# A graph layer on one core: x turned uncentred, its deviation applied in ScalarE's copies, attention biases added behind the turn

## The chip, the cores and the metric

One core of one Trainium2 chip. The metric is the device time of one launch in microseconds (us). Instructions are named by their line in the kernel before; PE is TensorE, PEld its weight loads, DVE is VectorE, ACT is ScalarE, POOL is GpSimd, SP is SyncE.

## What is computed

`x` is (128, 768) float32: 128 nodes. Cut to what matters:

```
xn = layernorm(x)                                   # (x - mean) / sqrt(var + 1e-5)
h  = elu(gat_layer(xn, W1, 8 heads of 768))         # 4096 edges, softmax over the edges of a node
g  = gat_layer(h, W2 (6144 x 768), 1 head)
q, k, v = xn @ qkv_w.T + qkv_b                      # 12 heads of 64
m  = (relu features of q, k) . v / den, then @ proj_w.T + proj_b
x  = x + g + m
x  = x + ffn(layernorm(x))                          # 768 -> 48 -> gelu -> 768
```

`gat_layer` is `hh = x @ W`; two scores per node and head (dot products of hh with a_src and a_dst); a leaky relu of their sum for each edge, a softmax over the sources of each node; the weighted sum of hh; a bias.

## The kernel before, in words

**Weights.** Nearly all the work is 120 *steps*: each takes 128 rows x 768 columns of a weight matrix (384 KB) and adds its product with 128 rows of the turned activations to a PSUM bank pair `acc`. The steps stand in groups of six: `ORDER = h0 q k h1 v h2 h3 h4 h5 l0 h6 l1 h7 l2 ... l7 out` (h: a head of layer 1, l: an eighth of layer 2), so step 0 to 5 is h0, 6 to 11 q, 12 to 17 k, 24 to 29 v, 114 to 119 out. SP loads the weights in that order into 12 buffers `raw` (L286), and a load waits until its buffer is free.

**Split and whole steps.** A split step is made of three products of rounded parts, to keep float32 accuracy: ACT rounds the weights to `w_hi` (L352), DVE takes the rest as `w_lo` (L542), and PE multiplies hi by hi, lo by hi, hi by lo (six matmuls of 384 columns, L765). A whole step (those in the tuple `WHOLE`) multiplies the raw float32 weights with the turned float32 x: nothing for ACT and DVE, two matmuls of 384 columns, each shown as two records.

**Order.** Each engine runs one loop over the 120 steps, written out by hand: at iteration i, PE does step i, ACT rounds step i + 6 (`LEAD_HI`), DVE subtracts for step i + 5 (`LEAD_LO`). Everything else is hung on iterations: `HEAD_AT`, `BESIDE_AT`, `TAIL_AT` give for each stage of a head's attention the distance from the last step of its group (for head 0, the heads 1 to 7, and layer 2), `PAIR_STARTS` the steps at which pairs of attention heads begin. Each engine runs its instructions in program order, so a wait holds up all that stands behind it on that engine.

**The start.** x comes in two halves (SP, ACT). PE runs ten matmuls of no use, `keep_warm` (L688, 20 records, each waits for nothing but the identity, so it begins when POOL's `ident` is ready). DVE takes the statistics (L518 to L501), POOL the power (L333), DVE writes xn (L525) in three pieces of 1, 2 and 3 blocks of 128 columns (`PIECES`), PE turns them (L698; the third only behind step 0), ACT copies them to `xT` (L363) and rounds them to `xT_hi` (L365), DVE subtracts `xT_lo` (L534). DVE also builds one-hot matrices of the edges in eight instructions `hot_run` (L509), five before xT_lo and three behind; 32 small matmuls (L776) count the edges from them, behind step 4 (`COUNT_AT`), with one matmul (L852) that sums `w_sum`, which DVE reduces from `w_in` (L537). `w_in` (144 KB) is loaded by ACT's queue at the start.

**Biases.** The five bias rows (q, k, v, proj, b2) are loaded behind load 6, rounded by ACT at iteration 2 (L439) and by DVE at 4 (L567), and added by two matmuls (L733) with a selecting matrix `pick` (built by POOL, L315 and L339) at the end of q, k and v and at the start of out.

**Taking results.** ACT copies an h group out of PSUM (L375), and q and k (L451); PE turns q and k in six blocks (L682), ACT copies them to `qkT` in two halves (L456); v is copied in two (L462). The attention output is turned the same way and rounded by one ACT copy (L467) and one DVE subtraction (L658). Scores of a head are two DVE dots (L573) in one stage; SP loads the vectors of the next head (`vecs`, 768 KB, L305) only when both are done.

Of the kernel before, what the change touches and what calls it, by code (L numbers as in the profile page):

```python
# [13 lines left out]
P = 128  # L14
D = 768
HEADS = 8
# [41 lines left out]
WHOLE = (0, 1, 2, 3, 4, 28, 41, 46, 63)  # L58
# [4 lines left out]
WARM_START = 10  # L63
# [43 lines left out]
def build_gps_layer(nc, x, src, dst, w1, w2, qkv, proj, vectors, b1, rows, pm, w_in, b_in, w_out, out):  # L107
    ctx = ExitStack()
    with ctx:
# [40 lines left out]
        pick = sb("pick", [P, 4, P], F32R)  # L150
# [15 lines left out]
        rstd = sb("rstd", [P, 1])  # L166
# [18 lines left out]
        xn = hf  # L185
# [28 lines left out]
        xn_ready, var_ready, pick_ready = sem("xn_ready"), sem("var_ready"), sem("pick_ready")  # L214
# [53 lines left out]
        def _(sp):  # L268
            sp.dma_start(x_sb[:, 0:HALF], x[:, 0:HALF]).then_inc(x_landed, 16)
            sp.dma_start(ends[:, 0, :], src).then_inc(edges_landed, 16)  # L270
# [4 lines left out]
            for u in range(LOADS):  # L275
# [37 lines left out]
        def _(pool):  # L313
            def pick_row(r):
                nc.gpsimd.tensor_scalar(pick[:, r, :], ones[:, :], ident[:, r:r + 1], ident[:, LOW + r:LOW + r + 1],  # L315
                                        ALU.mult, ALU.add).then_inc(pick_ready, 1)

# [11 lines left out]
            for r in range(2):  # L329
                pick_row(r)  # L330
            for n in range(2):
                pool.wait_ge(var_ready, n + 1)
                nc.gpsimd.tensor_tensor(rstd[:, :], vpe[:, :], minus_half[:, :], ALU.pow).then_inc(rstd_ready, 1)  # L333
                if n == 0:
                    for r in range(2, 4):
                        pick_row(r)
                    pool.wait_ge(pick_ready, 4)

                    nc.gpsimd.tensor_scalar(pick[:, 3, :], pick[:, 3, :].bitcast(F32), ident[:, ROWS - 1:ROWS],  # L339
# [6 lines left out]
        def _(act):  # L346
# [9 lines left out]
            act.dma_start(w_in_sb[:, :, :], w_in).then_inc(w_in_landed, 16)  # L356
# [3 lines left out]
            for k, (t0, t1) in enumerate(PIECES):  # L360
                act.wait_ge(xT_psum, k + 1)
                piece = small[:, 0:P] if k == 0 else wk[:, k - 1, 0:(t1 - t0) * P]
                nc.scalar.copy(xT[:, t0:t1, :].rearrange("p t n -> p (t n)"), piece).then_inc(xT_f_ready, 1)  # L363
# [6 lines left out]
            def take(c):  # L370
# [4 lines left out]
                nc.scalar.copy(halves(h[:, c % 2, :]), blocks(acc[BANK[g]])).then_inc(h_ready, 1)  # L375
# [34 lines left out]
            def elu_exp(c):  # L410
                act.wait_ge(y_ready, c + 1)
                if c:
                    act.wait_ge(elu_ready, c)
                nc.scalar.activation(et[:, :], yt[:, :], ACT.Exp, bias=minus_one[:, 0:1], scale=1.0).then_inc(elu_exp_ready, 1)  # L414

            def hidden_hi(c):
                act.wait_ge(elu_ready, c + 1)
                nc.scalar.activation(hid_hi[:, c * TB:(c + 1) * TB, :].rearrange("p t n -> p (t n)"), hf[:, :],
                                     ACT.Identity, bias=minus_one[:, 0:1], scale=1.0).then_inc(hid_hi_done, 1)
# [16 lines left out]
            for i in range(len(STEPS)):  # L436
# [9 lines left out]
                for n, g in enumerate((G_Q, G_K)):  # L446
                    if i == LAST[g] + QK_TAKE:
# [3 lines left out]
                        nc.scalar.copy(halves(qk[:, :]), blocks(acc[BANK[g]])).then_inc(qkv_ready, 1)  # L451
                    if i == LAST[g] + QK_TURNED:
                        act.wait_ge(qkT_psum, n + 1)
                        act.wait_ge(count_psum, 1)
                        for a in range(2):
                            last = nc.scalar.copy(qkT[:, 3 * a:3 * a + 3, n, :],  # L456
                                                  wk[:, a, 0:HALF].rearrange("p (t n) -> p t n", t=3))
                        last.then_inc(qkT_ready, 1)
                if i == LAST[G_V] + V_TAKE:
                    act.wait_ge(step_done, LAST[G_V] + 1)  # L460
                    for a in range(2):
                        last = nc.scalar.copy(v1[:, a * 6:a * 6 + 6, 0:MD],  # L462
                                              acc[BANK[G_V]][:, a, 0:HALF].rearrange("p (h d) -> p h d", d=MD))
# [25 lines left out]
        def _(dve):  # L489
# [45 lines left out]

# [409 lines left out]
```

## Time and profile before

| | us |
|---|---|
| median of 3 runs | 181.55 (181.3 to 181.78) |
| the profiled execution, its own time | 182.44 |
| its span, first to last instruction | 180.7 |
| PE busy | 174.6 (97%) |
| DVE busy | 159.3 (88%) |
| ACT busy | 143.3 (79%) |
| POOL busy | 6.9 (4%) |

The profile shows one execution. The end of a matmul is modelled, so an always busy PE can still hold short waits; how far apart matmuls start says more. In the timeline a row stands for several instructions of one kind: start, length, engine, line, operation, result and operands, count, and in brackets the idle time before it with what ended it.

### The profile page before, as it was taken

The page shows a single profiled execution, that of the slowest core. Times are in us where ns is not written, and L with a number is a line of the kernel's source. Part 1 is how long each engine was busy: PE and PEld are TensorE (multiplying, and loading weights), DVE is VectorE, ACT ScalarE, POOL GpSimd, SP SyncE. Part 2 cuts the span into 40 slices and gives each one's busy share as a digit, 9 for nine tenths or more (in the row PEclk, how much of TensorE's full clock was granted, in tenths as well). Part 3 has the DMA queues.
Part 4 walks back from the last instruction along what each step waited for, and adds up shares of the span by engine and source line. Part 5 has one row for each costly group of instructions (what it writes and reads, how often), then busy time and mean ns, then how long its engine had stood idle before and what let it go on. Part 6 is the DMA issues. An engine that isn't in the chain of part 4 may idle for free.

```text
span 180.7 us, 3048 instructions
## 1 busy us (share of the span) xinstructions
PE 174.6 (97%) x1051; PEld 160.6 (89%) x1051; DVE 159.3 (88%) x266; ACT 143.3 (79%) x252; POOL 6.9 (4%) x18
## 2 busy tenths in 40 slices
PE   6899999999999999999999999999999999999992
PEld 6667999999989987989989799999999999999770
DVE  3869997995999999999996999999999899999361
ACT  3149958987799986798988979997999999874531
POOL 7500000010000000000000000000000000000010
PEclk9999999999999999999999999999999999999999
DMA  5999999999999799999998299989998999930002
GB/s 149 300 407 405 404 364 374 401 409 397 401 408 400 256 322 388 367 367 304 397 380 332 72 352 393 318 282 331 336 317 286 344 376 407 390 121 0 0 0 87
DMA packets 20178, 55.75 MB, mean 309 GB/s; under 512 B 2778, under 2 KB 3642, under 8 KB 20164
## 3 DMA queue, kind: packets, MB, share of 16 engines
q1 hardware_dynamic: 19588, 55.02, 83.4%
q10 hardware_dynamic: 576, 0.56, 1.0%
q8 instruction: 8, 0.13, 0.3%
q14 instruction: 6, 0.05, 0.1%
HBM read 55.17 MB, written 0.39 MB: 308 GB/s over the span
## 4 chain that ended last, share of the span: by engine, by line
PE 93%; DVE 2%; DMA 2%; ACT 0%; issue 0%; POOL 0%; DVEq 0%
PE acc L765 72%; PE wk L805 6%; PE wk L815 4%; PE small L829 3%; DMA x_sb<-in_x_dram 2%; PE small L838 1%; PE wk L682 1%; PE small L776 1%; PE acc L733 1%; PE small L891 1%; PE plane L797 1%; DVE hf L666 1%; PE wk L698 1%; PE plane L793 1%; PE acc L902 1%; PE acc L877 0%
## 5 line engine op out<-in xcount | busy, mean ns | idle before, releaser
L542 DVE TENSOR_TENSOR w_lo<-raw,w_hi 128x768 fp32r<-128x768 f32 x111 | 100.7, 951 | 3.5 <-ACT w_hi L352 3.3
L352 ACT CAST w_hi<-raw 128x768 fp32r<-128x768 f32 x111 | 90.9, 853 | 7.3 <-DMA raw<-in_qkv_dram 2.3
L765 PE MATMUL acc<-w_hi,xT_hi 128*128 128x384 f32 x114 | 32.0, 362 | 0.0
L765 PE MATMUL acc<-w_hi,xT_lo 128*128 128x384 f32 x114 | 29.2, 336 | 0.0
L765 PE MATMUL acc<-w_lo,xT_hi 128*128 128x384 f32 x114 | 29.1, 335 | 0.0
L765 PE MATMUL acc<-w_hi,hid_hi 128*128 128x384 f32 x96 | 25.7, 348 | 0.0
L765 PE MATMUL acc<-w_lo,hid_hi 128*128 128x384 f32 x96 | 24.5, 335 | 0.0
L765 PE MATMUL acc<-w_hi,hid_lo 128*128 128x384 f32 x96 | 24.4, 335 | 0.0
L765 PEld LDWEIGHTS acc<-w_hi,xT_hi 128*128 128x128 f32 x114 | 19.4, 189 | 2.3 <-issue 1.0
L765 PEld LDWEIGHTS acc<-w_hi,xT_lo 128*128 128x128 f32 x114 | 20.6, 188 | 0.0
L765 PEld LDWEIGHTS acc<-w_lo,xT_hi 128*128 128x128 f32 x114 | 20.6, 188 | 0.0
L573 DVE CUSTOM_DVE_ANT_0 dump<-h,vecs 128x768 f32<-128x768 f32 x18 | 17.2, 957 | 2.4 <-issue 1.3
L765 PEld LDWEIGHTS acc<-w_hi,hid_lo 128*128 128x128 f32 x96 | 17.4, 188 | 0.0
L765 PEld LDWEIGHTS acc<-w_lo,hid_hi 128*128 128x128 f32 x96 | 17.3, 188 | 0.0
L765 PEld LDWEIGHTS acc<-w_hi,hid_hi 128*128 128x128 f32 x96 | 16.4, 189 | 0.8 <-issue 0.7
L765 PE MATMUL acc<-raw,xT 128*128 128x384 f32 x36 | 14.2, 534 | 0.0
L406 ACT ACTIVATE yt<-wk,b_sb 128x128 f32<-128x128 f32 x48 | 13.4, 397 | 0.0
L805 PE MATMUL wk<-attT,h 128*128 128x128 f32 x96 | 12.0, 275 | 0.0
L805 PEld LDWEIGHTS wk<-attT,h 128*128 128x128 f32 x96 | 11.8, 191 | 0.0
L765 PEld LDWEIGHTS acc<-raw,xT 128*128 128x128 f32 x36 | 6.9, 205 | 4.1 <-issue 0.9
L375 ACT COPY h<-acc 128x768 f32<-128x768 f32 x9 | 7.2, 802 | 1.2 <-PE acc L765 1.2
L414 ACT ACTIVATE et<-yt,columns 128x768 f32<-128x768 f32 x8 | 8.0, 1001 | 0.0
(122 smaller groups left out, 186.6 us busy)
## 6 DMA issues: line engine op xcount, KB each, us to landing
raw<-in_w_dram SPq DMA_DIRECT2D x96, 384.0 KB, 6.9
raw<-in_qkv_dram SPq DMA_DIRECT2D x18, 384.0 KB, 9.0
vecs<-in_vectors_dram SPq DMA_DIRECT2D x9, 768.0 KB, 6.3
raw<-in_proj_dram SPq DMA_DIRECT2D x6, 384.0 KB, 5.7
x_sb<-in_x_dram SPq DMA_DIRECT2D x1, 192.0 KB, 3.1
x_sb<-in_x_dram ACTq DMA_DIRECT2D x1, 192.0 KB, 3.3
out_dram<-yt ACTq DMA_DIRECT2D x1, 192.0 KB, 1.9
out_dram<-yt SPq DMA_DIRECT2D x1, 192.0 KB, 2.3
```

Source lines behind the costliest of these rows:

```text
L352: nc.scalar.copy(w_hi[:, n % PARTS, :], raw_of(s)).then_inc(hi_done, 1)
L375: nc.scalar.copy(halves(h[:, c % 2, :]), blocks(acc[BANK[g]])).then_inc(h_ready, 1)
L406: last = nc.scalar.activation(yt[:, t * P:(t + 1) * P], block(wk, t), ACT.Identity, bias=b1_sb[:, c, t:t + 1], scale=1.0)
L414: nc.scalar.activation(et[:, :], yt[:, :], ACT.Exp, bias=minus_one[:, 0:1], scale=1.0).then_inc(elu_exp_ready, 1)
L542: nc.vector.tensor_tensor(w_lo[:, n % PARTS, :], raw_of(s), w_hi[:, n % PARTS, :].bitcast(F32), ALU.subtract).then_inc(lo_done, 1)
L573: return nc.vector.tensor_tensor_reduce(out=dump[:, :], in0=h[:, c % 2, :], in1=vecs[:, a, :], scale=1.0, scalar=0.0, op0=ALU.mult, op1=AL ...
L666: nc.vector.tensor_tensor(hf[:, c0:c1], acc[BANK[G_OUT]][:, a, 0:c1 - c0], x_sb[:, c0:c1], ALU.add).then_inc(res_ready, 1)
L682: last = nc.tensor.transpose(block(wk, t), tile[:, t * P:(t + 1) * P], ident[:, :])
L765: last = nc.tensor.matmul(bank[:, a, 0:c1 - c0], left, right[:, c0:c1], start=opens and k == 0, stop=closes and k == len(passes) - 1)
L805: last = nc.tensor.matmul(block(wk, t), h[:, c % 2, cols], attT[:, :], start=True, stop=True)
L815: last = nc.tensor.matmul(wk[:, h, m * MF:(m + 1) * MF], pm_sb[rows_, m * P:(m + 1) * P], qkT[rows_, t, :, :].rearrange("p a n -> p (a n)" ...
L829: last = nc.tensor.matmul(small[:, h * P:(h + 1) * P], feats[:, h, k_at:k_at + P], feats[:, h, q_at:q_at + P], start=(m == 0), stop=(m == 1))
```

## The change

- The warm-up matmuls (12 in place of 10) use `ones` for both operands and wait for `ones` alone. Then PE turns x itself, three blocks as each half lands; then the rows of the q, k and v biases (3 x 768, loaded by ACT's queue in the place of w_in) in six small turns; three more warm-up matmuls; and last the mean as a row. ACT copies the turned x and the turned biases; DVE subtracts the mean's row from the turned x (3 pieces). `rstd` is left out there: ACT applies it as a scale when it copies h, q, k and v out of PSUM.
- q and k get their biases as ACT's per-partition bias behind the turn (six instructions each in place of two); v's bias is added to the turned attention output (six ACT and six DVE instructions in place of one each). The matmuls of `add_rows` stay for out alone; POOL builds one pick matrix, behind rstd. Loading and rounding the rows moves to load 48 and iterations 60 and 61.
- `w_in` is loaded behind load 14 by SP and reduced at iteration 13; its matmul goes to step 15 and its copy to iteration 17. The dst ends stay; the src ends are loaded behind load 0.
- Steps 4, 41, 46 and 63 become split, steps 38, 47, 48, 60 and 64 whole. The edge count stands behind step 3, four hot runs before xT_lo and four behind.
- The second dot of a head is a stage of its own (head 0 and layer 2); some stages, pairs and loads move by an iteration or more. Two biases of -1 are immediates.

The diff, cut to its core:

```diff
-WHOLE = (0, 1, 2, 3, 4, 28, 41, 46, 63)
+WHOLE = (0, 1, 2, 3, 28, 38, 47, 48, 60, 64)
-WARM_START = 10
+WARM_START, WARM_BEFORE_MEAN = 12, 3
-STAGES = ("take scores row add_scores maximum exponent normalise "
+STAGES = ("take scores more_scores row add_scores maximum exponent normalise "
-HEAD_AT = dict(zip(STAGES, (1, 13, 17, 17, 16, 19, 17, 20, 22, 21, 24, 25, 26, 27, 29, 32)))
-BESIDE_AT = dict(zip(STAGES, (1, 2, 7, 7, 8, 8, 9, 10, 12, 11, 13, 14, 15, 16, 19, 21)))
-TAIL_AT = dict(zip(STAGES, (0, 1, 2, 1, 2, 3, 6, 5, 5, 5)))
+HEAD_AT = dict(zip(STAGES, (2, 13, 14, 17, 16, 16, 19, 17, 20, 23, 22, 24, 25, 26, 27, 29, 31)))
+BESIDE_AT = dict(zip(STAGES, (1, 2, 2, 7, 7, 8, 8, 9, 10, 12, 12, 13, 14, 15, 16, 19, 21)))
+TAIL_AT = dict(zip(STAGES, (0, 1, 1, 2, 1, 3, 3, 6, 5, 6, 5)))
-QK_TAKE, QK_TURN, QK_TURNED, V_TAKE = 0, 2, 2, 3
-PAIR_STARTS = (32, 45, 51, 57, 64, 70)
+QK_TAKE, QK_TURN, QK_TURNED, V_TAKE = 0, 2, 2, 2
+PAIR_STARTS = (32, 45, 51, 58, 64, 69)
-AO_TURN, AO_HI, AO_LO = (PAIR_STARTS[-1] + k for k in (12, 12, 13))
+AO_TURN, AO_HI, AO_LO = (PAIR_STARTS[-1] + k for k in (11, 12, 13))
-HOT_BEFORE_LO, HOT_BEHIND_LO = 5, 3
+HOT_BEFORE_LO, HOT_BEHIND_LO = 4, 4
-COUNT_AT, COUNTED_AT, SCALED_AT = 4, 10, 17
+COUNT_AT, COUNTED_AT, SCALED_AT = 3, 10, 18
-ROWS_AFTER, SMALLS_AFTER, VECS_AFTER, FIRST_VECS_AFTER = 6, 18, 13, 16
-ROW_SPLIT_AT, LOW_ROWS_AT = 2, 4
+ROWS_AFTER, SMALLS_AFTER, VECS_AFTER, FIRST_VECS_AFTER = 48, 23, 12, 18
+ROW_SPLIT_AT, LOW_ROWS_AT = 60, 61
+W_IN_AFTER, SUM_AT = 14, 13
...
-            act.dma_start(w_in_sb[:, :, :], w_in).then_inc(w_in_landed, 16)
+            act.dma_start(dump[0:3, :], rows[0:3]).then_inc(att_bias_landed, 16)
...
-            for k, (t0, t1) in enumerate(PIECES):
-                act.wait_ge(xT_psum, k + 1)
...
+            for a in range(2):
+                act.wait_ge(xT_psum, a + 1)
+                nc.scalar.copy(x_turned[:, a * HALF:(a + 1) * HALF], wk[:, a, 0:HALF]).then_inc(x_turned_ready, 1)
+            act.wait_ge(att_bias_psum, 1)
+            nc.scalar.copy(att_bias[:, :, :].rearrange("p t n -> p (t n)"), small[:, 0:3 * TB]).then_inc(att_bias_ready, 1)
...
-                nc.scalar.copy(halves(h[:, c % 2, :]), blocks(acc[BANK[g]])).then_inc(h_ready, 1)
+                if c < HEADS:
+                    act.wait_ge(rstd_ready, 1)
+                    nc.scalar.activation(halves(h[:, c % 2, :]), blocks(acc[BANK[g]]), ACT.Identity,
+                                         scale=rstd[:, 0:1]).then_inc(h_ready, 1)
...
-                        for a in range(2):
-                            last = nc.scalar.copy(qkT[:, 3 * a:3 * a + 3, n, :],
-                                                  wk[:, a, 0:HALF].rearrange("p (t n) -> p t n", t=3))
+                        for t in range(TB):
+                            last = nc.scalar.activation(qkT[:, t, n, :], block(wk, t), ACT.Identity,
+                                                        bias=att_bias[:, t, n:n + 1], scale=1.0)
...
-            spread()
-            dve.wait_ge(rstd_ready, 1)
-            for t0, t1 in PIECES:
-                cols = slice(t0 * P, t1 * P)
-                nc.vector.tensor_scalar(xn[:, cols], x_sb[:, cols], mv[:, 0:1], rstd[:, 0:1],
-                                        ALU.subtract, ALU.mult).then_inc(xn_ready, 1)
+            nc.vector.bn_aggr(mv[:, :], stats[:, :, :]).then_inc(mean_ready, 1)
...
+            for k, (t0, t1) in enumerate(PIECES):
+                if k == 0:
+                    dve.wait_ge(mean_psum, 1)
+                dve.wait_ge(x_turned_ready, 1 if t1 <= TB // 2 else 2)
+                nc.vector.tensor_tensor(xT[:, t0:t1, :], x_turned[:, t0 * P:t1 * P].rearrange("p (t n) -> p t n", n=P),
+                                        plane[:, 0:P].unsqueeze(1).broadcast_to([P, t1 - t0, P]),
+                                        ALU.subtract).then_inc(xT_f_ready, 1)
...
-                    nc.tensor.matmul(plane[:, 0:P], ident[:, :], ones[:, :], start=True, stop=True)
+                    nc.tensor.matmul(plane[:, 0:P], ones[:, :], ones[:, :], start=True, stop=True)
             pe.wait_ge(const_ready, 4)
+            keep_warm(WARM_START)
             pe.wait_ge(ident_ready, 1)
-            keep_warm(WARM_START)
...
-            turn_x(0)
-            turn_x(1)
+            for a, landed in enumerate((x_landed, x_landed_2)):
+                pe.wait_ge(landed, 16)
+                for t in range(3 * a, 3 * a + 3):
+                    last = nc.tensor.transpose(block(wk, t), x_sb[:, t * P:(t + 1) * P], ident[:, :])
+                last.then_inc(xT_psum, 1)
+            pe.wait_ge(att_bias_landed, 16)
+            for t in range(TB):
+                last = nc.tensor.transpose(small[:, 3 * t:3 * t + 3], dump[0:3, t * P:(t + 1) * P], ident[0:3, 0:3])
+            last.then_inc(att_bias_psum, 1)
+            keep_warm(WARM_BEFORE_MEAN)
+            pe.wait_ge(mean_ready, 1)
+            nc.tensor.transpose(plane[:, 0:P], mv[:, 0:1].broadcast_to([P, P]), ident[:, :]).then_inc(mean_psum, 1)
...
-                rows_close = ends_here and g in (G_Q, G_K, G_V)
-                if rows_close:
-                    last = add_rows(g, bank)
...
-                if i == 0:
-                    turn_x(2)
                 if i == COUNT_AT:
+                    count_edges()
+                if i == SUM_AT + 2:
                     pe.wait_ge(w_sum_ready, 1)
```

## Rows read from the trace of the kernel before

**Rows 1.** The page: busy time, and TensorE's granted clock in 40 slices.
```profile
PE 174.6 (97%) x1051; PEld 160.6 (89%) x1051; DVE 159.3 (88%) x266; ACT 143.3 (79%) x252; POOL 6.9 (4%) x18
...
PEclk9999999999999999999999999999999999999999
```
**Rows 2.** Windows: stretch, length, busy by engine, clock, DMA's busy share, GB/s.
```profile
5.00:10.00 5.00, 4.49 (x13) 2.81 (x13) 4.22 (x12) 0.64 (x2) 2.37 (x4) 1.00 0.99 314
...
35.00:40.00 5.00, 5.00 (x34) 4.93 (x32) 4.96 (x11) 4.43 (x8) 0.75 (x1) 1.00 1.03 402
...
60.00:75.00 15.00, 15.00 (x86) 13.24 (x85) 14.85 (x28) 12.17 (x23) 0.00 (x0) 1.00 0.91 318
```
**Rows 3.** Timeline of the first 22 us, PE.
```profile
1.62 4.61 PE L688 MATMUL plane<-ones,ident 128*128 128x128 f32 x20 [1.62 <-POOL ident L324]
...
6.73 0.47 PE L698 MATMUL small<-ident,hf 128*128 128x128 f32 x1 [0.51 <-DVE hf L525]
...
7.60 2.90 PE L765 MATMUL acc<-raw,xT 128*128 128x384 f32 x4
...
10.83 5.33 PE L765 MATMUL acc<-raw,xT 128*128 128x384 f32 x16
...
17.95 0.59 PE L765 MATMUL acc<-w_hi,xT_hi 128*128 128x384 f32 x2
```
**Rows 4.** Timeline of the same stretch, POOL.
```profile
0.90 0.20 POOL L321 MEMSET ones<- 128x128 f32 x1
...
5.60 0.55 POOL L333 TENSOR_TENSOR rstd<-vpe,columns 128x1 f32<-128x1 f32 x1 [1.77 <-DVE vpe L501]
```
**Rows 5.** Timeline of the same stretch, DVE.
```profile
6.19 1.19 DVE L525 TENSOR_SCALAR hf<-x_sb,mv,rstd 128x128 f32<-128x128 f32 x3 [0.68 <-POOL rstd L333]
...
7.52 3.15 DVE L509 TENSOR_TENSOR scratch<-column,endf 128x1024 bf16<-128x1024 bf16 x5
...
12.40 0.96 DVE L534 TENSOR_TENSOR xT_lo<-xT,xT_hi 128x768 fp32r<-128x768 f32 x1 [1.73 <-ACT xT_hi L365]
...
13.83 1.90 DVE L509 TENSOR_TENSOR scratch<-column,endf 128x1024 bf16<-128x1024 bf16 x3
...
15.63 3.57 DVE L542 TENSOR_TENSOR w_lo<-raw,w_hi 128x768 fp32r<-128x768 f32 x4
```
**Rows 6.** The chain that ended last: start, length, what.
```profile
16.31 1.83 PE small L776 x32
...
25.51 0.34 PE acc L733 x2
25.85 2.08 PE acc L765 x12
27.93 0.66 PE wk L682 x6
```
**Rows 7.** Timeline around step 27: ACT, then DVE, then PE.
```profile
40.15 0.84 ACT L352 CAST w_hi<-raw 128x768 fp32r<-128x768 f32 x1 [0.65 <-DMA raw<-in_qkv_dram]
...
41.32 0.29 DVE L593 CUSTOM_DVE_ANT_0 score<-expo,count 128x128 f32<-128x128 f32 x1 [0.61 <-ACT expo L387]
...
41.73 1.82 DVE L542 TENSOR_TENSOR w_lo<-raw,w_hi 128x768 fp32r<-128x768 f32 x2
...
43.12 0.51 PE L765 MATMUL acc<-w_hi,xT_hi 128*128 128x384 f32 x2
```
**Rows 8.** Groups by line and shape: busy time, mean ns of one.
```profile
L675 DVE TENSOR_TENSOR yt<-acc,hf 128x384 f32<-128x384 f32 x1 | 0.6, 558 | 1.5 <-PE acc L902 1.5
...
L673 DVE TENSOR_TENSOR expo<-score,plane 128x128 f32<-128x128 f32 x1 | 0.3, 288 | 1.3 <-ACT score L478 1.3
...
L456 ACT COPY scratch<-wk 128x384 f32<-128x384 f32 x4 | 1.7, 482 | 0.0
...
L406 ACT ACTIVATE yt<-wk,b_sb 128x128 f32<-128x128 f32 x48 | 13.4, 397 | 0.0
```
**Rows 9.** Timeline of the DMA issues of SP, 25 to 50 us.
```profile
37.02 0.33 SPq L305 DMA_DIRECT2D vecs<-in_vectors_dram  x1
```

More of the change, by code:

```diff
@@ L289, in _ @@
                         sp.dma_start(raw_of(s), weight_view(u)[:, s % STEPS_PER_LOAD, :]).then_inc(first_landed[s], 16)
+                if u == 0:
+                    sp.dma_start(ends[:, 0, :], src).then_inc(edges_landed, 16)
+                if u == W_IN_AFTER:
+                    sp.dma_start(w_in_sb[:, :, :], w_in).then_inc(w_in_landed, 16)
                 if u == ROWS_AFTER:
@@ L413, in elu_exp @@
                     act.wait_ge(elu_ready, c)
-                nc.scalar.activation(et[:, :], yt[:, :], ACT.Exp, bias=minus_one[:, 0:1], scale=1.0).then_inc(elu_exp_ready, 1)
+                nc.scalar.activation(et[:, :], yt[:, :], ACT.Exp, bias=-1.0, scale=1.0).then_inc(elu_exp_ready, 1)
             def hidden_hi(c):
@@ L418, in hidden_hi @@
                 nc.scalar.activation(hid_hi[:, c * TB:(c + 1) * TB, :].rearrange("p t n -> p (t n)"), hf[:, :],
-                                     ACT.Identity, bias=minus_one[:, 0:1], scale=1.0).then_inc(hid_hi_done, 1)
+                                     ACT.Identity, bias=-1.0, scale=1.0).then_inc(hid_hi_done, 1)
             def keep_att(t):
@@ L466, in _ @@
                     act.wait_ge(aoT_psum, 1)
-                    nc.scalar.copy(halves(ao_hi[:, :]), blocks(wk)).then_inc(aoT_hi_done, 1)
+                    for t in range(TB):
+                        last = nc.scalar.activation(ao_hi[:, t * P:(t + 1) * P], block(wk, t), ACT.Identity,
+                                                    bias=att_bias[:, t, 2:3], scale=1.0)
+                    last.then_inc(aoT_hi_done, 1)
                 if i + LEAD_HI < len(STEPS) and SPLIT[i + LEAD_HI]:
@@ L628, in divide @@
                                         ALU.mult).then_inc(ao_ready, 1)
[L630 removed]
+            stages = {"scores": scores, "more_scores": more_scores, "maximum": maximum, "normalise": normalise, "elu": elu, "hidden_lo": hidden_lo}
             pair_stages = {"features": features, "divide": divide}
@@ L657, in _ @@
                     dve.wait_ge(aoT_hi_done, 1)
-                    nc.vector.tensor_tensor(halves(ao_lo[:, :]), blocks(wk), halves(ao_hi[:, :].bitcast(F32)),
-                                            ALU.subtract).then_inc(aoT_lo_done, 1)
+                    for t in range(TB):
+                        cols = slice(t * P, (t + 1) * P)
+                        last = nc.vector.scalar_tensor_tensor(out=ao_lo[:, cols], in0=block(wk, t), scalar=att_bias[:, t, 2:3],
+                                                              in1=ao_hi[:, cols].bitcast(F32), op0=ALU.add, op1=ALU.subtract)
+                    last.then_inc(aoT_lo_done, 1)
                 if i + LEAD_LO < len(STEPS) and SPLIT[i + LEAD_LO]:
@@ L728, in add_rows @@
             def add_rows(g, bank):
-                pe.wait_ge(pick_ready, 5)
+                pe.wait_ge(pick_ready, 2)
                 pe.wait_ge(row_parts_ready, 1)
                 for a, (c0, c1) in enumerate(parts_of(g)):
-                    last = nc.tensor.matmul(bank[:, a, 0:c1 - c0], pick[:, {G_Q: 0, G_K: 1, G_V: 2, G_OUT: 3}[g], :],
-                                            row_parts[:, c0:c1], start=(g == G_OUT), stop=(g != G_OUT))
-                return last
+                    nc.tensor.matmul(bank[:, a, 0:c1 - c0], pick[:, :], row_parts[:, c0:c1], start=True, stop=False)
             def step(s, parts=(0, 1)):
@@ L741, in step @@
                 ends_here = j == GROUPS[g][2] - 1
-                rows_close = ends_here and g in (G_Q, G_K, G_V)
-                closes = ends_here and g != G_OUT and g not in G_L2_PARTS[:-1] and not rows_close
+                closes = ends_here and g != G_OUT and g not in G_L2_PARTS[:-1]
                 if j == 0:
```

84 lines of the change are left out of this document (42 added, 42 removed).

## The prediction

> **What bounds the kernel now.** I read the busy times first: PE stands at 97%, DVE at 88, ACT at 79 [rows 1]. Then the chain that ended last, which is PE from 7 us to the end of the steps; then the windows, the start of the timeline, and the slack of each step's weights. Three things are to be seen.
> (a) From 7.6 us on PE goes from step to step without a stall, so a matmul taken out there is time won. Twelve matmuls of split steps take 2.08 us [rows 6], 1.04 us a step; 16 records of whole steps 5.33 with an overlapping end [rows 3], starting 0.32 apart, 1.29 a step. A whole step costs PE 0.25 more.
> (b) PE's start runs at the low of its two levels. The page prints 1.00 for the clock of every slice [rows 1], but the spacing shows which level it was: the 20 warm-up records of 128 columns take 4.61 us, 0.21 each by their starts, and the four of step 0 take 2.90, against 0.32 each in steps 1 to 4 [rows 3]. So 1.2 GHz until about 10.7 us, and 2.4 from there. What ran before the rise: warm-up to 6.2, a gap of 0.5, turns, step 0.
> (c) The DMA engines are busy all the time from 5 to 60 us (0.99 to 1.03, 402 GB/s), and only later have room (0.91) [rows 2]. So in the first third a weight tile lands when the bytes ahead of it have gone, whatever PE does.
>
> **Where supply meets PE.** The tile of step 29 lands at 40.1; ACT rounds it at 40.15, its exponent of head 0 stands behind that, DVE's normalising waits for the exponent until 41.32, and behind that stands step 27's w_lo, the first of two from 41.73, ready at 42.67. PE takes it at 43.12 [rows 7]. The slack is 0.45 us. Every byte loaded before tile 29 is still loaded before it (w_in only goes behind load 14); only two row loads of 15 KB leave, 0.08 us at 402 GB/s. In the new order ACT also adds the scores ahead of step 27's rounding, so rounding 27, rounding 29 and the exponent run in line, 0.3 us short of holding PE. So step 27 can't begin before 42.6: the start can give at most 0.5 us, however early PE begins.
>
> **The start, worked out.** Warm-up begins when `ones` is written, at 1.10 + 0.15 = 1.25, not 1.6 [rows 3, 4]. Twelve matmuls are 24 records of 0.2135 at the low level, 5.1 us: they end at 6.4 if the clock stays low, and hold the turns although x is there (DVE's statistics of it are done before POOL's power at 5.60, [rows 4]). At the high level a record takes half: with a rise at 5.2, the middle of 4 to 6.4, they end at 5.8. I take that: the row nearest is the warm-up itself, which had not brought the rise at 6.2, but it began 0.37 later, was shorter, and was followed by a gap that is now filled. Then, at the high level: six turns at 0.66/6 [rows 6], 0.66; six small ones, between 1.83/32 = 0.06 (the count's small matmuls) and 0.11 each, so 0.5; three warm-up matmuls, 6 x 0.11 = 0.66; the mean's turn and its signal, 0.3. DVE can subtract the mean at **M = 7.9**. The mean itself is ready before 5.6: the power (0.55, [rows 4]) is off the path, but the queue on PE takes its place.
> The clock rules of the Trainium skill (TensorE: Matmul & The Clock Gate, Part 1) say that the number of matmuls run at the low level differs from run to run of one kernel. The three times of before lie within 0.5 us and don't decide it; by that rule M would differ between executions, by as much as the cases below.
>
> From M: three subtractions of 128, 256 and 384 columns, by [rows 8] 0.29, about 0.42 and 0.56, overlapped 1.15 in all (xn took 1.19, [rows 5]); the cast of the ends 0.2; eight hot runs, 3.15 + 1.90 = 5.05; xT_lo 0.9 and no wait of 1.73 now, since xT_hi needs only ACT. The hot runs end at M + 7.4 = 15.3, against 15.73 [rows 5], where w_sum's 0.64 stood among them. PE meanwhile: step 0 at M + 0.5 = 8.4 (its tile was there by 7.6 before, [rows 3], and comes a little earlier now), steps 0 to 3 are 5.2, so it reaches the count at 13.6 and **waits 1.7 us for the hot runs**. The count is 1.83 [rows 6], with signal 1.9: 17.2. Step 4, now split, 1.04: **step 5 at 18.3, against 17.95** [rows 3], 0.3 late. Its w_lo follow the hot runs at 0.87 each and keep ahead; the rows' rounding (0.8 on ACT, 0.95 on DVE) no longer stands among them.
> What was won at the front is thus spent: the turns (0.5 + 0.5), half of step 0's price and the power are paid for by PE's idle wait for DVE, which is the same chain in both kernels.
>
> **From step 5 to 27.** The bias matmuls of q and k go, 2 x 0.34 [rows 6]; w_sum's matmul comes in between, 0.15, and needs a reduction that DVE can place, since there its subtractions wait for landings. 18.3 - 17.95 - 0.68 + 0.15 = -0.2: step 27 at 42.9, just above the bound of 42.6.
>
> **Behind step 27.** v's bias matmuls, -0.34. Whole steps: 28, 41, 46, 63 were four; 28, 38, 47, 48, 60, 64 are six: +0.50. Net +0.16. PE doesn't wait for a converted step there (each w_lo of those stretches ends 1.3 to 5 us before its step begins, bar 0.5 and 0.8 at steps 30 and 31, whose late `vecs` now come sooner), so what ACT and DVE save is idle time, not time.
>
> **Costed at nothing, with the cover.** ACT: six biased copies for two, by 48 in 13.4 us and 4 in 1.7 [rows 8]: 1.7 for 0.85, three times; scales on ten copies, 0.1 to 0.2 each. ACT is 79% busy, and waits for landings up to 60 us; uncovered it would be +2.5 on ACT before w_hi. DVE: six subtractions for one at iteration 82, between 6 x 0.16 and 6 x 0.29 = 1.7 against 0.95, under 3 us of slack. POOL's picks: no reader until step 114. The rows' loads at 48 and their rounding at 60: slack 3.7. The second dot, one subtraction (0.91) later, delays SP, which waits there for both dots: `vecs` was issued at 37.02 [rows 9], now about 38, and load 31 stands behind it (before, ahead). It lands at some 44 and is needed by 47.4 (step 31 at 49.4 less 2). The later stages move within their slack. The end behind the steps (9 us) is untouched.
>
> **The sum.** -0.2 + 0.16 = -0.04, that is none, against the profiled execution's 182.44 (span 180.7). The median of the runs is 0.9 below that one; I apply the difference to it: 181.5. A measurement of this kernel can tell about 0.3%, 0.55 us, from no change.
>
> **The rivals.**
> - *PE's queue at the start (slower).* PE is held in program order: if the clock rises only behind the turned x, the warm-up ends at 6.4, four turns and more are slow, M = 9.0, and each 0.1 of M passes through the hot runs to step 5. Step 27 is 0.9 late, the end +1.05: 182.6. If the rise comes no sooner than before (10.7): turns 1.3, small ones 0.9, three matmuls 1.3, M = 10.2, +2.25: 183.8. It decides from M = 8.4. For: the low level held in before until 10.7 although the warm-up was 4.6 us long. Against: PE is now never idle from 1.25 to M. Chance 0.3.
> - *Supply is not the bound (faster).* With the rise at 4, M = 7.2, step 5 at 17.6, step 27 0.9 early if tile 29 comes early too, because w_in's transfer no longer mixes with the first loads (314 GB/s in that stretch against 402 [rows 2]; a full rate there would bring 1.1 us) and SP issues load 0 0.4 earlier. End -0.75: 180.8. Against: w_in's bytes come back at load 14. Chance 0.18.
> - *The cover fails behind step 27* (the six-piece copies or the late vectors reach PE): each late tile shifts all behind it; 0.5 to 1: 182.2. Chance 0.07.
> - *The change brings nothing where it claims most*: that is my forecast, by another way: the start is bounded by DVE's hot runs and tile 29, the added whole steps eat v's matmuls. With M of 7.4 to 8.3 the end lies between 181.2 and 181.9. Chance 0.45.
>
> **How the numbers follow.** The likeliest case gives 181.5. The range takes it, the faster case down to 180.9 and the first slower one with a part of the second, up to 183.0; outside lie the slowest end and the fastest. Faster by over 0.3% is the second rival with a little of the forecast's edge, 0.22; slower is the first and third less what stays under 0.55 us, 0.33; the rest 0.45.
>
> **What the profile would show.** Right: warm-up matmuls until near 6 us, the subtraction of the mean at 7.4 to 8.3, PE idle before the count for over a microsecond, hot runs ended near 15.3, step 5 near 18, no bias matmuls before step 114, ACT waiting for tile 29 at about 40, whole steps of 1.29. Wrong: a rise of the clock before 4 or after the turns; a count that begins without a wait; tile 29 landed before 39.5; PE spacing above 0.18 in split steps behind 45 us.

## The result, and the profile after

The changed kernel takes 183.65 us (median of 5, 183.34 to 184.01) against 181.56 (median of 5, 181.3 to 182.16): ratio 1.0112, interval 1.0093 to 1.0131. It is slower by 2.1 us, where no change was forecast and 183.0 was the upper end. The profiled execution took 184.01, its span is 182.2.

The page after, busy time:

```profile
PE 174.7 (96%) x1060; PEld 160.5 (88%) x1060; DVE 158.9 (87%) x270; ACT 144.7 (79%) x264; POOL 5.4 (3%) x15
```

PE does as much as before, 0.1 us apart [rows 1]; the time is in waits. Timeline of the start after, PE and DVE:

```profile
1.16 5.49 PE L709 MATMUL plane<-ones 128*128 128x128 f32 x24 [1.16 <-POOL ones L324]
...
6.44 1.06 PE L717 MATMUL wk<-ident,x_sb 128*128 128x128 f32 x6
...
7.43 0.53 PE L721 MATMUL small<-ident,dump 3*128 3x3 f32 x6
...
7.89 0.94 PE L709 MATMUL plane<-ones 128*128 128x128 f32 x6
...
8.97 1.08 DVE L536 TENSOR_TENSOR xT<-yt,plane 128x128 f32<-128x128 f32 x3 [3.52 <-PE plane L725]
...
9.32 5.43 PE L786 MATMUL acc<-raw,xT 128*128 128x384 f32 x16 [0.38 <-DVE xT L536]
...
13.48 2.49 DVE L517 TENSOR_TENSOR scratch<-column,endf 128x1024 bf16<-128x1024 bf16 x4
...
16.12 2.00 PE L796 MATMUL small<-scratch 128*128 128x128 bf16 x32 [1.37 <-DVE scratch L517]
```

Twelve warm-up matmuls (24 records) hold PE until 6.4; the turns, the biases and three more matmuls follow; DVE has waited 3.5 us when it subtracts the mean at **M = 8.97**. Steps 0 to 3 run at the high level, 5.43 us for 16 records, and then PE waits for the hot runs, which end at 15.97. Step 5 begins at 19.05, against 17.95 [rows 3].

The second place is head 7's attention. Timeline of ACT and PE after, then of the kernel before in another profile (b1, below):

```profile
138.29 0.40 ACT L398 ACTIVATE att<-score,columns 128x128 f32<-128x128 f32 x1 [0.28 <-DVE columns L605]
138.60 1.55 ACT L353 CAST w_hi<-raw 128x768 fp32r<-128x768 f32 x2
140.06 0.26 ACT L404 COPY attT<-plane 128x128 f32<-128x128 f32 x1
...
138.75 0.33 PE L817 MATMUL plane<-ident,att 128*128 128x128 f32 x1 [0.36 <-ACT att L398]
...
140.37 1.60 PE L825 MATMUL wk<-attT,h 128*128 128x128 f32 x12 [0.23 <-ACT attT L404]
```

```profile
136.66 0.40 ACT L391 ACTIVATE att<-score,columns 128x128 f32<-128x128 f32 x1 [0.23 <-DVE columns L595]
...
137.12 0.33 PE L797 MATMUL plane<-ident,att 128*128 128x128 f32 x1
138.35 1.50 PE L805 MATMUL wk<-attT,h 128*128 128x128 f32 x12
```

After, PE waits twice: for the scaled attention and then for the turned copy, which stands behind two roundings on ACT. From the turn to the aggregation it is 1.62 us against 1.23, and the turn itself comes 0.45 later behind step 88 (138.75 - 136.14 against 137.12 - 134.96). From step 88 to step 91 PE takes 5.59 us, against 4.64 and 4.65 in the three profiles of before: 1.0 us.

### The profile page after: what moved, and what is told of

Same layout as the page of the kernel before. It is cut to its first block, busy times and chain, and to the rows that moved or that the text cites. A ratio compares the mean times of both kernels' runs of the same rounds, so it can differ in the third digit from the quotient of the medians.

```text
span 182.2 us, 3081 instructions
## 1 busy us (share of the span) xinstructions
PE 174.7 (96%) x1060; PEld 160.5 (88%) x1060; DVE 158.9 (87%) x270; ACT 144.7 (79%) x264; POOL 5.4 (3%) x15
## 4 chain that ended last, share of the span: by engine, by line
PE 91%; DVE 5%; ACT 1%; issue 1%; POOL 0%; ACTq 0%; POOLq 0%
PE acc L786 67%; PE wk L825 6%; PE wk L835 4%; PE plane L709 3%; PE small L849 3%; DVE scratch L517 3%; PE small L858 1%; PE small L796 1%; PE wk L703 1%; ACT w_hi L353 1%; PE small L911 1%; PE plane L817 1%; DVE hf L686 1%; PE plane L813 1%; PE acc L922 1%
## 5 line engine op out<-in xcount | busy, mean ns | idle before, releaser
L551 DVE TENSOR_TENSOR w_lo<-raw,w_hi 128x768 fp32r<-128x768 f32 x110 | 99.2, 951 | 3.7 <-ACT w_hi L353 3.6
L353 ACT CAST w_hi<-raw 128x768 fp32r<-128x768 f32 x110 | 89.9, 854 | 6.8 <-PE acc L786 4.9
L786 PE MATMUL acc<-w_hi,xT_hi 128*128 128x384 f32 x112 | 30.7, 354 | 0.0
L786 PE MATMUL acc<-w_hi,xT_lo 128*128 128x384 f32 x112 | 28.6, 336 | 0.0
L786 PE MATMUL acc<-w_lo,xT_hi 128*128 128x384 f32 x112 | 28.6, 336 | 0.0
L612 DVE SCALAR_TENSOR_TENSOR hf<-et,yt 128x768 f32<-128x768 f32 x8 | 7.6, 951 | 0.0
L618 DVE SCALAR_TENSOR_TENSOR hid_lo<-hf,hid_hi 128x768 fp32r<-128x768 f32 x8 | 7.6, 951 | 0.0
```

Source lines behind the costliest of these rows:

```text
L353: nc.scalar.copy(w_hi[:, n % PARTS, :], raw_of(s)).then_inc(hi_done, 1)
L551: nc.vector.tensor_tensor(w_lo[:, n % PARTS, :], raw_of(s), w_hi[:, n % PARTS, :].bitcast(F32), ALU.subtract).then_inc(lo_done, 1)
L612: nc.vector.scalar_tensor_tensor(out=hf[:, :], in0=et[:, :], scalar=1.0, in1=yt[:, :], op0=ALU.min, op1=ALU.max).then_inc(elu_ready, 1)
L618: nc.vector.scalar_tensor_tensor(out=hid_lo[:, at, :].rearrange("p t n -> p (t n)"), in0=hf[:, :], scalar=-1.0, in1=hid_hi[:, at, :].rearr ...
L786: last = nc.tensor.matmul(bank[:, a, 0:c1 - c0], left, right[:, c0:c1], start=opens and k == 0, stop=closes and k == len(passes) - 1)
```

## The experiments

Ratios are to the kernel before, run beside. "Step n at t" is when PE's first matmul of it starts.

**Second profiles: b1, b2, a1.** No edit.

> The kernel before once more, for a second profile. Theory (the profile on which the forecast was built shows an execution whose clock rose late, 10.7 us): here the clock rises at some other time between 4 and 8 us, and step 5 begins at 16.2 to 17 in place of 17.95; step 27 at 42.3 to 43.2 all the same, since its weights then hold it. Rival (the rise at 10.7 belongs to the kernel): 17.9 again.

> The kernel before, a third profile, with the same expectations: step 5 at 16.2 to 17 if the rise is early, 17.9 if it is at 10 to 11.

> The changed kernel once more, for a second profile. Theory (the mean's subtraction follows the clock: 9.0 at a rise at 6.9, 8.1 at 5.4): mean subtracted at 7.9 to 9.0, hot runs ended 7.0 later, step 5 10.08 later, and 1.0 us lost again at steps 88 to 91.

Times 181.83, 181.99 and 183.26; spans 180.1, 180.2, 181.5. The start of b1, PE:

```profile
1.62 4.60 PE L688 MATMUL plane<-ones,ident 128*128 128x128 f32 x20 [1.62 <-POOL ident L324]
...
7.52 1.56 PE L765 MATMUL acc<-raw,xT 128*128 128x384 f32 x4
...
9.24 5.33 PE L765 MATMUL acc<-raw,xT 128*128 128x384 f32 x16
...
14.55 2.00 PE L776 MATMUL small<-scratch 128*128 128x128 bf16 x32
16.36 0.59 PE L765 MATMUL acc<-w_hi,xT_hi 128*128 128x384 f32 x2
```

Step 0 takes 1.56 us where it took 2.90 [rows 3]: the clock rose during it, behind the same warm-up. Step 5 stands at 16.36 and 16.38 in b1 and b2. **The profile on which the forecast was built showed a late rise, and a start 1.6 us slower than these two.** But step 27 stands at 42.47 and 42.51, against 43.12 [rows 7]: only 0.6 of the 1.6 is left. The ACT timeline of b1 shows why:

```profile
27.40 1.79 ACT L352 CAST w_hi<-raw 128x768 fp32r<-128x768 f32 x2 [1.99 <-DMA raw<-in_qkv_dram]
...
39.61 0.84 ACT L352 CAST w_hi<-raw 128x768 fp32r<-128x768 f32 x1 [0.63 <-DMA raw<-in_qkv_dram]
```

and PE's timeline the place where the late rounding reaches it:

```profile
34.33 0.87 PE L682 MATMUL wk<-ident,qk 128*128 128x128 f32 x6 [0.75 <-ACT qk L451]
```

ACT waits 2.0 us for a tile behind head 0's vectors, its later work slides, and PE waits for the copy of k: steps 18 to 24 take 8.00 us, against 7.05 in the first profile of before and in both of after. In a1 the mean is subtracted at 8.26, step 5 stands 10.09 behind it, at 18.35, and step 27 at 42.98. So like with like (b1 and a1) the change is 2.0 us late at step 5, 0.5 at step 27, 0.5 at step 89, 1.4 at step 91 and 1.4 at the end.

**e1, a shorter warm-up.**

```diff
-WARM_START, WARM_BEFORE_MEAN = 12, 3
+WARM_START, WARM_BEFORE_MEAN = 6, 3
```

> The changed kernel with 6 warm-up matmuls in place of 12 ahead of the turned x. Theory (the start is PE's queue, and DVE's hot runs hang on the mean behind it): the 6 end near 3.8 us, x is turned at once at the low level, the mean is subtracted at about 7.4 to 7.8 in place of 8.97, the hot runs end at 14.4 to 14.9 in place of 15.98, and step 5 begins 1.1 to 1.5 us earlier; time 183.65 less 0.9 to 1.4, so 182.3 to 182.8. If the bytes bound the first third, step 27 stays at 43.7 and the time within 0.3 of 183.65. If the lower clock decides instead, steps 0 to 3 are slow (2.6 us each) and step 5 begins no earlier than 18.5.

183.04 us (182.61 to 184.87, 10 runs), ratio 1.0072 (1.0039 to 1.0105). PE waits for the three bias rows, 0.65 us, the mean is subtracted at 7.12, and step 5 stands 10.07 behind it, at 17.19 (the row at 16.07 is step 4). PE's timeline of e1:

```profile
3.99 0.93 PE L717 MATMUL wk<-ident,x_sb 128*128 128x128 f32 x6
5.58 0.53 PE L721 MATMUL small<-ident,dump 3*128 3x3 f32 x6 [0.65 <-DMA dump<-in_rows_dram]
...
14.26 2.00 PE L796 MATMUL small<-scratch 128*128 128x128 bf16 x32 [1.38 <-DVE scratch L517]
16.07 0.59 PE L786 MATMUL acc<-w_hi,xT_hi 128*128 128x384 f32 x2
...
17.19 0.51 PE L786 MATMUL acc<-w_hi,xT_hi 128*128 128x384 f32 x2
```

The start theory holds, but of the 1.9 us gained at step 5 0.5 is gone by step 31. PE loses it at head 0's turned attention, whose copy stands on ACT behind the rounding of tile 31; that tile waits for its bytes, since head 1's vectors are now loaded ahead of it. Step 27 began at 41.81, earlier than in any of the three profiles of before. The spread of the times grew; e6, below, shows a late rise with so short a warm-up.

**e2, the turned copy back at 11.**

```diff
-BESIDE_AT = dict(zip(STAGES, (1, 2, 2, 7, 7, 8, 8, 9, 10, 12, 12, 13, 14, 15, 16, 19, 21)))
+BESIDE_AT = dict(zip(STAGES, (1, 2, 2, 7, 7, 8, 8, 9, 10, 12, 11, 13, 14, 15, 16, 19, 21)))
```

> The changed kernel with the copy of the turned attention (turned_att of the heads 1 to 7) back at distance 11 from 12 on ScalarE. Theory (part of the loss lies at head 7, where the copy stands behind two roundings and PE waits for it ahead of the aggregation at 140.4): that wait of 0.5 us goes, time 183.65 less 0.4 to 0.5, 183.2. Rival (only the biased copies of the attention output delay that stretch): no difference. Other rival: at 11 ScalarE waits for PE seven times, 0.3 to 1.2 us each, its roundings come later, and the time grows.

184.06 us (4 runs), ratio 1.0119 (1.0081 to 1.0156): no gain. In the profile the aggregation of head 7 comes 0.4 sooner after the turn (1.22 against 1.62) and steps 88 to 91 take 5.09, but PE lost 0.7 us between steps 65 and 86 that the changed kernel doesn't lose, and ACT's waits for the turn rose from 2.8 us to 6.7, as the second rival had it. The distance of 12 was a fair trade.

**e3 and e5, the attention output.** e3 rounds it in one piece each and leaves v's bias out; e5 keeps the six pieces and moves them, with the turn ahead of them:

```diff
-AO_TURN, AO_HI, AO_LO = (PAIR_STARTS[-1] + k for k in (11, 12, 13))
+AO_TURN, AO_HI, AO_LO = (PAIR_STARTS[-1] + k for k in (25, 26, 27))
```

> The changed kernel with the attention output rounded by one ScalarE copy and one VectorE subtraction, as before; v's bias is left out. Theory: six pieces cost 0.9 us on ScalarE and 0.7 on VectorE just ahead of head 7's softmax, whose chain PE meets at step 89; the wait of about 0.45 us before the turned attention goes, and with it a part of the one before the aggregation; time 183.65 less 0.4 to 0.9. Rival (off the path, as the forecast had it): within 0.2 of 183.65.

> The changed kernel with the turn and the rounding of the attention output 14 iterations later (94 to 96 in place of 80 to 82), behind head 7's softmax; the pieces stay six and six. Theory (the pieces cost PE 1.0 us only because they stand ahead of head 7's softmax): steps 88 to 91 take 4.6 us in place of 5.6, and the ratio to before falls by 0.5% from 1.011, to 1.005 to 1.007, as with one piece. Rival (the pieces cost ScalarE and VectorE time wherever they stand): PE is held elsewhere and the ratio stays at 1.010 or more.

e3: 182.9 us, ratio 1.0056 (1.0027 to 1.0085), steps 88 to 91 in 4.59. e5: 182.34 (12 runs), ratio 1.0047 (1.002 to 1.0074), steps 88 to 91 in 4.51. The pieces cost 1.0 us there by their place alone. The late place has a price of its own: from step 114 to the end e5 takes 16.43 us, the changed kernel 16.15 (more on this at e9).

**e7, the same pieces put into the kernel before.**

```diff
-                    nc.scalar.copy(halves(ao_hi[:, :]), blocks(wk)).then_inc(aoT_hi_done, 1)
+                    for t in range(TB):
+                        last = nc.scalar.activation(ao_hi[:, t * P:(t + 1) * P], block(wk, t), ACT.Identity,
+                                                    bias=minus_one[:, 0:1], scale=1.0)
+                    last.then_inc(aoT_hi_done, 1)
```

with the six subtractions in the same way; the bias of -1 changes the output's value.

> The kernel before with the attention output rounded in six ScalarE and six VectorE pieces with a per-partition bias of -1 (the output's value is changed by that), nothing else. Theory: head 7's softmax comes late and PE waits at steps 88 to 91; ratio 1.003 to 1.006. Rival (the loss there needs the other moves of the change, the turned copy at 12 above all): ratio 1.000 to 1.002.

183.29 us (5 runs), ratio 1.0084 (1.0049 to 1.0119), more than expected; steps 88 to 91 in 5.65, so again 1.0 us there, and no other part of the change is needed for it. PE's wait is plain in the timeline of e7, at the turn of head 7's attention:

```profile
139.15 0.33 PE L803 MATMUL plane<-ident,att 128*128 128x128 f32 x1 [0.94 <-ACT att L391]
```

**e4, step 4 whole and ahead of the count.**

```diff
-WHOLE = (0, 1, 2, 3, 28, 38, 47, 48, 60, 64)
+WHOLE = (0, 1, 2, 3, 4, 28, 38, 47, 48, 60, 64)
-COUNT_AT, COUNTED_AT, SCALED_AT = 3, 10, 18
+COUNT_AT, COUNTED_AT, SCALED_AT = 4, 10, 18
```

> The changed kernel with step 4 whole and ahead of the edge count, as before (11 whole steps). Theory: PE waits some 1.5 us for the hot runs, and the whole step (1.29) fits into that wait; step 5 begins 0.9 to 1.04 us earlier, at about 18.0; time 183.65 less 0.8 to 1.0, 182.7. Rival (the hot runs do not bound, PE's own work does): plus 0.25.

182.99 us (7 runs), ratio 1.0081 (1.0043 to 1.012). Step 5 stands 8.95 behind the subtraction in place of 10.08: the whole step fits into PE's wait. PE's timeline of e4:

```profile
8.70 6.72 PE L786 MATMUL acc<-raw,xT 128*128 128x384 f32 x20 [0.38 <-DVE xT L536]
15.50 2.00 PE L796 MATMUL small<-scratch 128*128 128x128 bf16 x32
17.30 0.60 PE L786 MATMUL acc<-w_hi,xT_hi 128*128 128x384 f32 x2
```

**e6, the edits of e1, e4 and e5 together.**

> The changed kernel with three edits together: 6 warm-up matmuls, step 4 whole and ahead of the count, the attention output's rounding 14 iterations later. Theory (three separate losses): step 5 begins near 16.2 us with the mean subtracted near 7.2, and the ratio to before is 1.011 less 0.004, 0.004 and 0.005, so 0.997 to 1.000. Rival (from an early start the next bound is the landing of the tiles or the conversions by step 30): step 5 is early but step 31 is not, and the ratio stays above 1.002.

182.37 us (181.54 to 184.17, 12 runs), ratio 1.004 (1.0011 to 1.0069). Theory (0.997 to 1.000) missed. The profile caught a late rise: six turns 1.51 us, where they took 0.93 in e1, the mean at 8.24 and step 0 mostly at the low level, 0.64 a record. Three repairs that gave 0.4, 0.3 and 0.65% gave 0.7 together. The rival named the landings as the next bound; this profile, whose step 5 began only at 17.93, doesn't test that, so why the gains don't add up here was not shown.

**e8, the kernel before without the bias matmuls of q, k and v** (these biases are left out).

```diff
-                rows_close = ends_here and g in (G_Q, G_K, G_V)
+                rows_close = False
```

> The kernel before without the six matmuls that add the biases of q, k and v (these biases are left out). Theory (PE is the bound from step 0 on, so 1.03 us taken out of it is won, unless tile landings hold it): span about 1.0 us less, ratio 0.994 to 0.996. Rival (step 27's weights hold PE to 42.6 at the earliest, as forecast): 0.45 plus v's 0.34, ratio 0.996 or more.

181.16 us (10 runs), ratio 0.9966 (0.9944 to 0.9988): some 0.6 us for 1.03 us of matmuls. The first theory (0.994 to 0.996) is not met, the rival just; the interval holds both. In the profile PE again waits 0.8 us for the copy of k.

**e12 and e13, half of head 0's vectors not loaded** (384 KB less ahead of tile 17, or of tile 19 after; both dots of head 0 use the source vector).

```diff
-                        sp.dma_start(vecs[:, :, :], vectors[c:c + 1].partition_broadcast(P)
+                        if c == 0:
+                            sp.dma_start(vecs[:, 0:1, :], vectors[c:c + 1, 0:1].partition_broadcast(P)
...
-in1=vecs[:, a, :],
+in1=vecs[:, a if c else 0, :],
```

> The kernel before with half the bytes of head 0's vectors (384 KB less ahead of tile 17; both dots of head 0 use the source vector, so the scores of head 0 differ). Theory (from a usual start, step 5 at 16.4, PE is held by landings until step 27: 42.5 where its own work would allow 41.5): tiles from 17 on land 0.9 to 1.0 us earlier, step 27 at 41.5 to 41.7, ratio 0.994 to 0.996. Rival (landings have slack): 1.000.

> The changed kernel with the same half of the bytes. Theory (its late start, step 5 at 18.3, makes PE's own work the bound until step 27, so the landings are cover): no gain, ratio 1.010 to 1.012, step 27 10.08 + 24.6 behind the mean's subtraction. Rival (both kernels are held by landings and the change loses elsewhere): a gain of 0.5%, ratio 1.006.

e12: 180.83 us (10 runs), ratio 0.996 (0.9929 to 0.9992), step 27 at 41.28, 25.16 behind step 5, where b1 took 26.11. e13: 183.38 us (6 runs), ratio 1.009 (1.0057 to 1.0122), which holds the theory's 1.010 to 1.012 and the rival's 1.006; in the profile step 27 is 24.62 behind step 5 (42.33 - 17.71), as in the changed kernel with all its bytes (24.63). So from a usual start the kernel before is held by bytes, and the changed kernel, which starts later, mostly isn't. But e13, too, lost 0.7 us between steps 28 and 31, again at the copy behind tile 31 (timelines of ACT and of PE in e13):

```profile
44.37 1.80 ACT L357 CAST w_hi<-raw 128x768 fp32r<-128x768 f32 x2 [2.08 <-DMA raw<-in_w_dram]
...
46.07 0.26 ACT L408 COPY attT<-plane 128x128 f32<-128x128 f32 x1
...
46.38 1.60 PE L829 MATMUL wk<-attT,h 128*128 128x128 f32 x12 [0.40 <-ACT attT L408]
```

**e9 and e11, the bias part alone in the kernel before.** e9 is the kernel before with the biases behind the turn, w_in still loaded at the start, the rows' rounding late, the attention output's rounding 12 iterations later:

```diff
+            act.dma_start(dump[0:3, :], rows[0:3]).then_inc(att_bias_landed, 16)
...
-                rows_close = ends_here and g in (G_Q, G_K, G_V)
+                rows_close = False
...
-AO_TURN, AO_HI, AO_LO = (PAIR_STARTS[-1] + k for k in (12, 12, 13))
+AO_TURN, AO_HI, AO_LO = (PAIR_STARTS[-1] + k for k in (24, 25, 26))
```

e11 leaves out q's and k's bias and copies them in two halves again.

> The kernel before with one part of the change alone: the biases of q, k and v behind the turn (six matmuls less on PE, six-piece copies), the rows rounded at iterations 60 and 61, the attention output's rounding 12 iterations later; x centred, scaled and turned as before, nine whole steps as before. Theory (the loss of the change lies in its start and in the pieces ahead of head 7): ratio to before 0.994 to 0.997, the whole of it as without the six matmuls. Rival (the biased copies cost as much as the matmuls): 0.999 to 1.002.

> The kernel before with the biases behind the turn for v alone, those of q and k left out (two plain copies each, no six biased pieces): tells what ScalarE's pieces cost at iterations 13 and 19. Theory A (PE waits at steps 12 to 23 for tiles that are rounded late behind the pieces): ratio 0.996, against 0.999 with the pieces. Theory B (there the tile landings hold PE, whatever ScalarE does): 0.999 again.

e9: 182.0 us (12 runs), ratio 0.9993 (0.997 to 1.0016). e11: 181.68 (10 runs), ratio 1.0004 (0.9973 to 1.0034). The six-piece copies of q and k are not what holds e9: without them it is no faster. Its profile shows PE's weight load waiting 1.2 us for a w_lo, and ACT for tiles, 3.4 us in all. The list of waits of e9, from 10 to 45 us (sum, count, longest):

```profile
ACT w_hi L354 <- DMA raw<-in_qkv_dram: 3.4, 4, 2.0
...
PEld acc L781 <- DVE w_lo L551: 1.2, 1, 1.2
```

That profile is of the slowest of the 12 runs, that of e11 of the slowest of 10. But one loss stands in both and in no run with the rounding at its old place: from step 114 to the end e9 and e11 take 16.64 and 16.66 us, against 16.09 in e8 and 16.11 in b1. DVE's timeline of b1, then of e9 (`dump` is the first dot of layer 2):

```profile
164.65 0.96 DVE L573 CUSTOM_DVE_ANT_0 dump<-h,vecs 128x768 f32<-128x768 f32 x1 [0.40 <-ACT h L375]
```

```profile
154.44 11.38 DVE L551 TENSOR_TENSOR w_lo<-raw,w_hi 128x768 fp32r<-128x768 f32 x13
165.73 0.95 DVE L582 CUSTOM_DVE_ANT_0 dump<-h,vecs 128x768 f32<-128x768 f32 x1
```

In b1 DVE has caught up and waits for `h`; in e9, with the six subtractions 13 iterations later, it is still behind, and the dot comes 1.23 us behind step 114 (164.50) in place of 0.69. Of this 0.54 us, as much as the 0.3% that e8 gained, the late place is the likely cause: e5, which differs from the changed kernel in that alone, takes 16.43 against 16.15 there, and its dot comes 0.97 behind step 114 in place of 0.69. A kernel with the biases behind the turn and the rounding between the two places was not run.

**e10 and e14, can the change be made to win?** e10: 9 warm-up matmuls, with the edits of e4 and e5. e14: as e10, with the whole steps of before (two fewer) and

```diff
-ROWS_AFTER, SMALLS_AFTER, VECS_AFTER, FIRST_VECS_AFTER = 48, 23, 12, 18
+ROWS_AFTER, SMALLS_AFTER, VECS_AFTER, FIRST_VECS_AFTER = 48, 23, 13, 18
```

> The changed kernel with 9 warm-up matmuls, step 4 whole and ahead of the count, the attention output's rounding 14 iterations later: can the change be made to win? Theory: mean subtracted at 7.2 to 7.7 with a rise at 5 to 6, step 5 8.95 later, at 16.2 to 16.7, as in the kernel before; step 27 at 41.9 to 42.6; ratio 0.997 to 1.001. Rival (the tile landings and the pieces hold it by step 31): 1.003 or more.

> The changed kernel with 9 warm-up matmuls, the whole steps and the count's place of the kernel before, head 1's vectors loaded behind load 31 again (distance 13), the attention output's rounding 14 iterations later. Theory: against e10, two whole steps fewer (0.5 us of PE) and no wait for tile 31 ahead of head 0's aggregation; ratio to before 0.996 to 0.999. Rival (landings and the conversions of DVE, which the whole steps relieved, hold PE): 1.000 to 1.003.

e10: 181.91 us (10 runs), ratio 1.0007 (0.9981 to 1.0033). e14: 181.56 us (12 runs), ratio 0.9995 (0.9972 to 1.0017), between theory and rival. Together e4's and e5's edits with three warm-up matmuls fewer give 1.05%, about as much as 0.3 and 0.65 apart. The loss is repaired, and no gain over the kernel before is left that these runs could tell. e10's ratio lies in its theory's range, but in both profiles the mean came later than the theory had it (7.2 to 7.7): 8.17 and 8.12, no sooner than with twelve warm-up matmuls. In e10's profile, of its slowest run, step 27 stands 26.1 behind step 5: ACT waits for tiles again and PE 0.95 us for the copy of k, so from a start of 17.1 the changed kernel can be held by landings too.

## Why the prediction was wrong, step by step

The failed steps are two: the attention output's pieces, costed at nothing, which cost 1.0 us at head 7's attention, and the reference of the start, worth 0.6 us at step 27. Of the 1.4 us between the like profiles b1 and a1, 0.5 is there at step 27 and 0.9 comes at head 7.

- **The reference of the start: missed.** The forecast set 18.3 for step 5 against 17.95 and called it 0.3 late. The 17.95 came from one execution with a rise at 10.7; b1 and b2 stand at 16.4. By those the forecast's own 18.3 was 1.9 late, and its 42.9 for step 27 was 0.4 late, not 0.2 early. It noted that its profiled execution stood 0.9 us above the median and yet applied a difference of two profiles to the median. In the three profiles of before the rise lies at 10.7 in one and at 7.2 and 6.3 in the others. The Trainium skill (TensorE: Matmul & The Clock Gate, Part 1) says that the count of matmuls at the low level differs from run to run of one kernel. The three profiles agree; the forecast cited it for M alone, not for the rows it subtracted from.
- **M: right in mechanism, short in size.** 7.9 forecast, for a rise at 5.2; 8.97 in the profile after (rise at 6.9), 8.26 in a1, 8.07 to 8.35 in e2 to e5, whose rises lie at 5.1 to 5.6, and 7.64 in e13 (4.1). PE's queue, not the power, decides it, as written. The hot runs ended M + 7.0 (7.4 forecast), step 5 M + 10.08 (10.4), and PE waited for them.
- **Supply as a bound at step 27: right for the kernel before, wrong as a floor for both.** Before is held by landings from a usual start (42.5, and 41.3 with 384 KB less, e12). But "step 27 can't begin before 42.6", however early PE begins, failed: the changed kernel began it at 41.81 in e1 and 42.03 in e4, with all its bytes, and e8 at 41.65. Tile 29, which landed at 40.1 in the profile of the forecast, landed at 38.9, 38.8 and 38.8 there. The path was another too: in b1 PE loses its time at the turn of k, behind a tile that lands after head 0's vectors, and not at step 27's w_lo. What shrinks the loss from 2.0 us at step 5 to 0.5 at step 27 is that before is held and the changed kernel isn't.
- **PE's work from step 5 to 27: right.** -0.53 forecast; 19.05 to 43.68 is 24.63 against 25.17, -0.54. Behind 27 to step 88: +0.16 forecast; 0.0 measured (92.46 in both: 136.14 - 43.68 and 135.58 - 43.12).
- **"Costed at nothing": missed, the largest step.** The six ACT and six DVE pieces of the attention output took 1.73 and 1.64 us, and the forecast allowed 1.7 on DVE; but it took the slack of the weights, 3 us, for that of everything. The chain that broke was head 7's softmax, which has no such slack. e3, e5 and e7 show it three ways: 1.0 us at steps 88 to 91. In the changed kernel half of it goes when the turned copy stands at 11 again (5.09, e2); the kernel before, whose copy stands at 11, loses all of it at the turn once it has the pieces (5.65, e7). The rival "the cover fails behind step 27" had 0.5 to 1 us, and a chance of 0.07.
- **The slower rival** (PE's queue: 182.6 at M = 9.0) named the loss at the start, and the profile after met its M, with all the warm-up at the low level; measured against the usual start of before, M = 8.3 was already enough.
- **Between 1.4 and 2.1 us.** The like-for-like profiles differ by 1.4 us, the medians of the first comparison by 2.1. The rest, up to 0.7 us, stays open: quick executions of before (180.8 at the least) may profit from early tiles, of which the changed kernel makes less use, but that was not shown.
- **Scales on ACT's copies: right in size.** A pointer operand (a scale or bias read from a tile) cost 94 to 99 ns: h takes 802 ns by a copy and 896 with the scale, et 1001 with its bias from a tile and 902 with an immediate one. The Trainium skill (ScalarE: Activation LUTs, What ACT_TABLE_LOAD costs) has some 93 ns for each such operand, and the trace agrees. No wait of PE was traced to it.

Groups before, then after, for these figures: mean ns of one stands behind the busy time.

```profile
L414 ACT ACTIVATE et<-yt,columns 128x768 f32<-128x768 f32 x8 | 8.0, 1001 | 0.0
...
L375 ACT COPY h<-acc 128x768 f32<-128x768 f32 x9 | 7.2, 802 | 1.2 <-PE acc L765 1.2
```

```profile
L421 ACT ACTIVATE et<-yt 128x768 f32<-128x768 f32 x8 | 7.2, 902 | 0.0
...
L379 ACT ACTIVATE h<-acc,rstd 128x768 f32<-128x768 f32 x8 | 7.2, 896 | 0.0
```

## What to carry to other kernels

Before a difference of a microsecond is worked out at the start of a kernel, take two or three profiles of it: one of them may show a clock that rose late, and then what the change seems to save was never lost. When a copy is split into pieces, look at every chain that its engine feeds in those iterations, not only at the slack of the weights; and when it is moved to a quieter place, look at whether the engine has caught up by the next chain (in e5, 14 iterations later, it still cost 0.3 us at the end). Where PE waits for another engine's setup, work put into the wait is free (a whole step here), and work put ahead of that setup is paid in full.

## What the runs showed of the hardware

The high clock, by the trace's record of the granted clock, came at very different times for the same start: at 10.7 us in one profile of before and at 7.2 and 6.3 in the others, and in e7, e8 and e12, whose starts are unchanged, at 4.6, 5.6 and 5.2. e9 and e11, with six small turns behind the same warm-up, had it at 5.6 and 11.2. With six warm-up matmuls it came at 4.2 in e1 and at 10.6 in e6, with nine at 6.7 and 6.6, and with twelve between 4.1 and 6.9 in all seven profiles that had them. How these times are spread beyond one or a few profiles each is not known. The mean came earliest (7.12) with six and an early rise, where PE's queue was shortest, and at 8.24 with six and a late one.
